# A mixture-of-experts feed-forward: expert weights fetched tile by tile from DRAM by SyncE, in place of a preload and copies by VectorE

## The chip, the cores and the metric

One core of a Trainium2 chip. The metric is the device time of one execution in microseconds (us). A core has TensorE (PE, matmuls; PEld are its weight loads), VectorE (DVE), ScalarE (ACT), GpSimd (POOL) and SyncE (SP), which here only issues DMAs; 16 DMA engines serve the queues. Each engine runs its own instructions in order and waits on semaphores.

## The reference

Two layers over x of 2 x 1024 tokens, 128 wide. Each normalises x, computes an attention `s` and a feed-forward `g`, and adds `s * silu(g)`. Layer 0 has one head and 48 experts that choose tokens. Layer 1, in which the change lies:

```python
xn = _layernorm(x)
s = _L1_attn_ref(xn, ...)        # 16 heads of 8, causal, latent k and v
# its feed-forward
eid = argmax(x @ centroids.T)    # one of 8 experts for each token
alpha = sigmoid(sum(x * centroids[eid]))
xln = layernorm(x) * ln_g[eid] + ln_b[eid]
for e in range(8):
    h = relu(xln @ w1[e] + b1[e])            # 128 -> 512
    ffn += onehot[:, e] * (h @ w2[e] + b2[e])  # 512 -> 128
out = x + alpha * ffn
x = x + s * silu(out)
```

## The kernel before

**Attention of layer 1.** The 16 heads of two batches make 8 groups `g` of 4 heads. Each group has 12 steps (`NSTEP`) of 4 key blocks' scores: `score` (TensorE into `pT` or `pS`), exponentials `exps1` (ScalarE, L1638), `weigh` (TensorE into `pM`). The row maxima are computed ahead by 24 `unit`s a group: TensorE makes split-bf16 scores in `pS` (L845, L848), VectorE reduces them to `negm` (L1328, L1332), `split_m` splits them into three bf16 parts, `turn_m` turns them, `rows_m` copies them to `mrows` (L1355). SyncE stores these to `m_scr` (L421), waits for the landing and reads them back as rows 72 to 74 of the group's q stack (L423, `store_m`). The first score of a group waits for that. The stacks themselves, split q and k, are loaded by six DMAs a group (`load_stack`, L409, 192 KB each) out of `q_scr` and `k_scr`, three groups resident in a ring in `w1r`.

**Feed-forward of layer 1.** Tokens are sorted by expert: `route_a` and `sort_stage` on VectorE make `pos` (the place of each token) and `tile_e` (the expert of each of the 23 sorted tiles, `NSORT`). GpSimd scatters the normalised tokens to `xs_rows` (semaphore `s_pos`). From step `FFN0` = 11 on, one tile takes three steps: `sub` 0 turns it (TensorE L901), then ScalarE scales it (L1658); `sub` 1 is the first matmul (L905), bias (VectorE L1439) and relu; `sub` 2 the second (L911) and its bias (VectorE L1447), after which `s_fce` counts the tile as finished and SyncE stores it (L448). SyncE loads the tiles three ahead (L434, L445; the buffer is `y_sb` in the profile's names).

**Weights.** SyncE preloads w1, w2 and b2 of all 8 experts to `wall`, which lies in `mem1` (4.5 MB, ten DMAs). For each tile VectorE reads the expert's number into a register and copies that expert's weights into one of two buffers of `w_tile` (in `s_sb`), `b2_tile` and `s_tile`; this is `fetch_w`. Tiles 0 and 1 are fetched at steps 9 and 10, tile j+1 when `sub` is 0 for tile j. `s_wj` counts the copies. `smallW` holds b1, ln_g and ln_b of each expert as six columns.

All orders are written out by hand in one loop over the steps for each engine; nothing is scheduled by a tool. The lines in SyncE's order just around the change:

```python
            store_m(0)
            sp.wait_ge(sm["s_pos"], 16 * NT)
            for j in range(3):
                sp.dma_start(xs_in[:, j % 4, :], xs_t[:, j, :]).then_inc(s_xsl[j % 4], 16)
            for n in range(NG * NSTEP + 2):
```

## Time and profile before

| | us |
|---|---|
| median of 3 runs | 628.88 (628.68 to 635.64) |
| profiled execution, span | 628.4 |
| TensorE busy | 523.0 (83%) |
| VectorE busy | 402.8 (64%) |
| ScalarE busy | 319.0 (51%) |
| GpSimd busy | 165.9 (26%) |

The span runs from the first to the last instruction of one execution; of that execution there is no other time than its span, 0.5 us under the median. Layer 0 ends at about 196 us, layer 1's first score starts at 310 us, its sorted feed-forward runs from 348 to 577 us, and the kernel ends at 628 us. The busy shares are averages over stages with different limits; which wait ends last is read from the stretch in question.

### The profile page before, as it was taken

Reading aid. Unit: us, or ns where it says so; the run is one execution under the profiler, and the core shown is the slowest. Engines: PE = TensorE matmul, PEld = TensorE weight load, DVE = VectorE, ACT = ScalarE, POOL = GpSimd, SP = SyncE. Lnnn points to the kernel's source line nnn. Section 1 sums busy time; section 2 is a strip of 40 time slices with the busy share of each in tenths; the row PEclk is TensorE's granted clock in tenths of the full one; section 3 lists DMA queues with packets and bytes.
Section 4 is the critical chain, followed back from the end, with each engine's and each line's share of the span. In section 5 each row is a group of like instructions: output and inputs, shape, how many; then the busy total and the mean of one; then the engine's idle time right before and its main releaser. Section 6 shows DMA issues by size and latency. Waiting matters only on the chain. (4 is left out here: it accounts for less than half of the span.)

```text
span 628.4 us, 10229 instructions
## 1 busy us (share of the span) xinstructions
PE 523.0 (83%) x3597; PEld 297.1 (47%) x3597; DVE 402.8 (64%) x840; ACT 319.0 (51%) x622; POOL 165.9 (26%) x183
## 2 busy tenths in 40 slices
PE   3988859899983064597699999999999999999893
PEld 3556648556552023173233555545555455564321
DVE  6389934244441778169867878778777787875135
ACT  2443434454431164334057576666666667666663
POOL 2000001268884424001155202112021110211663
PEclk9999979999997575755579999999999999999986
DMA  4999930199335972121101101201112011000112
GB/s 124 291 282 143 235 86 8 55 223 217 43 44 93 313 201 108 67 110 80 56 26 55 67 27 36 79 13 67 37 29 81 16 59 44 17 6 13 27 39 71
DMA packets 100424, 56.34 MB, mean 90 GB/s; under 512 B 29924, under 2 KB 95742, under 8 KB 99198
## 3 DMA queue, kind: packets, MB, share of 16 engines
q1 hardware_dynamic: 95126, 50.45, 30.7%
q0 software_dynamic: 5248, 5.25, 5.1%
q8 instruction: 29, 0.48, 0.3%
q14 instruction: 21, 0.17, 0.1%
HBM read 40.38 MB, written 15.27 MB: 89 GB/s over the span
## 5 line engine op out<-in xcount | busy, mean ns | idle before, releaser
L1638 ACT ACTIVATE qk_mem<-pT 128x512 f32<-128x512 f32 (+3 forms) x320 | 147.8, 493 | 113.4 <-PE pT L870 107.9
L1332 DVE TENSOR_REDUCE negm<-pS 128x1 f32<-128x640 f32 (+3 forms) x128 | 128.8, 1020 | 24.4 <-PE pS L848 23.0
L845 PE MATMUL pS<-w1r 72*128 72x512 bf16 (+3 forms) x384 | 109.2, 361 | 10.1 <-DMA w1r<-k_scr 6.6
L870 PE MATMUL pT<-w1r 75*128 75x512 bf16 (+3 forms) x320 | 102.4, 336 | 3.8 <-DMA w1r<-m_scr 1.9
L558 POOL TENSOR_SCALAR_AFFINE_SELECT qk_mem<-qk_mem 128x512 f32<-128x512 f32 x64 | 42.7, 667 | 220.9 <-ACT qk_mem L1638 193.8
L885 PE MATMUL pM<-qk_mem,xnT 128*32 128x512 f32 (+3 forms) x768 | 83.6, 506 | 6.0 <-ACT qk_mem L1638 2.5
L1328 DVE TENSOR_REDUCE negm<-pS 128x2 f32<-128x256 f32 (+1 forms) x64 | 52.4, 819 | 13.3 <-PE pS L848 13.2
L848 PE MATMUL pS<-causal,identb 128*128 128x128 bf16 x256 | 58.3, 237 | 0.0
L845 PEld LDWEIGHTS pS<-w1r 72*128 72x128 bf16 x384 | 38.4, 107 | 29.6 <-DMA w1r<-k_scr 7.5
L496 POOL DMA_INDIRECT mem<-xn_rows,g_idx x24 | 23.6, 984 | 108.3 <-DVE s_idx L1212 101.3
L870 PEld LDWEIGHTS pT<-w1r 75*128 75x128 bf16 x320 | 32.4, 103 | 36.6 <-ACT qk_mem L1638 23.4
L508 POOL DMA_INDIRECT acc_rows<-y_sb,s_idx x24 | 37.9, 1577 | 21.8 <-DVE y_sb L1239 15.1
L848 PEld LDWEIGHTS pS<-causal,identb 128*128 128x128 bf16 x256 | 27.0, 106 | 23.4 <-issue 7.1
L1513 ACT ACTIVATE mem<-pS,nbias 128x1024 f32<-128x1024 f32 x16 | 17.9, 1117 | 30.6 <-DVE nbias L1164 30.6
L648 PE MATMUL pS<-qk_mem 128*128 128x512 f32 x64 | 31.0, 611 | 0.9 <-DVE v_sb L1138 0.9
L706 PE MATMUL pS<-w1r,xgT 128*64 128x512 f32 x96 | 30.1, 613 | 0.9 <-DVE xgT L1233 0.9
L1629 ACT ACTIVATE qk_mem<-pS 128x1024 f32<-128x1024 f32 (+3 forms) x32 | 23.8, 785 | 13.3 <-PE pS L870 12.9
L1439 DVE TENSOR_TENSOR hg<-pH,s_tile 128x512 f32<-128x512 f32 x23 | 15.9, 692 | 22.1 <-PE pH L905 22.1
L885 PEld LDWEIGHTS pM<-qk_mem,xnT 128*32 128x32 f32 x768 | 15.9, 108 | 28.7 <-issue 17.2
L658 PE MATMUL pT<-ident,mem 128*128 128x128 f32 x128 | 18.1, 287 | 13.6 <-ACT mem L1513 13.6
L911 PEld LDWEIGHTS pH<-s_sb,hg 128*128 128x128 f32 x184 | 22.3, 191 | 14.4 <-issue 14.4
L905 PEld LDWEIGHTS pH<-xlT,s_sb 128*128 128x128 f32 x184 | 22.3, 191 | 12.9 <-issue 12.9
(278 smaller groups left out, 852.3 us busy)
## 6 DMA issues: line engine op xcount, KB each, us to landing
w1r<-in_L_ffn_W_dram SPq DMA_DIRECT2D x24, 512.0 KB, 5.2
w1r<-q_scr SPq DMA_DIRECT2D x24, 192.0 KB
w1r<-k_scr SPq DMA_DIRECT2D x24, 192.0 KB
acc_rows<-s_sb SPq DMA_DIRECT2D x4, 1024.0 KB, 10.1
w1r<-acc_rows SPq DMA_DIRECT2D x16, 256.0 KB, 5.1
w2s<-in_L_ffn_W_dram SPq DMA_DIRECT2D x4, 768.0 KB, 13.1
mem<-in_L_ffn_w_dram SPq DMA_DIRECT2D x1, 2048.0 KB, 10.0
mem<-in_L_ffn_w_dram SPq DMA_DIRECT2D x8, 256.0 KB, 6.5
```

The source lines that it names most:

```text
L508: pool.indirect_dma_start(out=acc_rows, out_offset=bass.IndirectOffsetOnAxis(ap=s_idx[:, p:p + 1], axis=0), in_=y_sb[:, p % 4, :], in_offs ...
L558: pool.affine_select(out=blk_, in_=blk_, compare_op=ALU.is_ge, fill=0.0, base=0, pattern=[[0, GH], [1, P]], channel_multiplier=-1).then_in ...
L648: last = nc.tensor.matmul(pS[:, i % 2, h * 512:h * 512 + 512], qT[:, i * P:i * P + P], kT[:, b * S + h * 512:b * S + h * 512 + 512], start ...
L706: last = nc.tensor.matmul(pS[64 * e:64 * e + 64, p % 2, 0:512], xgT[:, p % 2, 64 * e:64 * e + 64], w1r[:, p % RING, NS * e:NS * e + NS, :] ...
L845: last = nc.tensor.matmul(pS[:, u % 2, at:at + w], stack(0, g)[0:KQ, h, qt * P:qt * P + P], stack(1, g)[0:KQ, h, k0:k0 + w], start=True, s ...
L848: last = nc.tensor.matmul(pS[:, u % 2, at + w - P:at + w], identb[:, :], causal[:, :], start=False, stop=True)
L870: nc.tensor.matmul(bank, stack(1, g)[0:KM, j, kt * P:kt * P + P], stack(0, g)[0:KM, j, q0:q0 + cols], start=True, stop=True).then_inc(sm[" ...
L885: last = nc.tensor.matmul(pM[32 * j:32 * j + 32, q0 - qc * 512:q0 - qc * 512 + cols], v_ext[:, g % 2, kt, j, :], pr1[:, n % 2, j, 0:cols], ...
L1328: nc.vector.tensor_reduce(negm[:, j:j + 2, qt], pS[:, u % 2, :].rearrange("p (a k) -> p a k", a=2)[:, :, 0:keys], AX.X, ALU.max, negate=Tr ...
L1332: nc.vector.tensor_reduce(negm[:, j, qt:qt + 1], pS[:, u % 2, 0:keys], AX.X, ALU.max, negate=True).then_inc(sm["s_um"], 1)
L1629: nc.scalar.activation(pr1[:, n % 2, 2 * a:2 * a + 2, 0:cols], pS[:, a, :].rearrange("p (j q) -> p j q", j=2)[:, :, 0:cols], ACT.Exp, scal ...
L1638: nc.scalar.activation(pr1[:, n % 2, j, 0:cols], pT[:, j % 2, 0:cols], ACT.Exp, scale=SC1).then_inc(sm["s_e1"], 1)
```

## The change

`wall` and its ten loads go, and `mem1` shrinks to what its other users need. The three small vectors of each expert, `smallW`, are stored once to a new DRAM array `small_rows` [8, 128, 6]. `fetch_w` goes from VectorE. In its place SyncE has `load_expert(j)`: it reads the tile's expert from `tile_e` into a register and issues four DMAs with that register in their addresses (3 KB, 256 KB, 256 KB, 64 KB) into the same two buffers. Tiles 0 and 1 are loaded behind the wait for the sorted rows, tile j+2 behind the store of tile j. ScalarE waits for all four DMAs (64 counts of `s_wl`) ahead of the first use.

```diff
--- before.py
+++ after.py
@@ -87,6 +87,7 @@
         m_scr = nc.dram_tensor("m_scr", [NG, 3 * GH * BT, P], bf16, kind="Internal").ap()
         xs_rows = nc.dram_tensor("xs_rows", [NSORT * P, D], fp32, kind="Internal").ap()
         ys_rows = nc.dram_tensor("ys_rows", [NSORT * P, D], fp32, kind="Internal").ap()
+        small_rows = nc.dram_tensor("small_rows", [E1, P, FC + 2], fp32, kind="Internal").ap()
 
 
         ident = sb("ident", [P, P])
@@ -110,7 +111,7 @@
         bqk = sb("bqk", [P, 2])
         bvo = sb("bvo", [P, 2, D])
         zeros = s_sb
-        mem1 = sb("mem1", [P, E1 * (2 * F1 + D)])
+        mem1 = sb("mem1", [P, 5 * S + NP * D])
         logits = mem1[:, 0:S]
         top_v = sb("top_v", [P, CAP])
         top_i = sb("top_i", [P, CAP], u32)
@@ -170,7 +171,6 @@
         cenT = sb("cenT", [P, E1])
         small_in = sb("small_in", [6 * E1, D])
         smallT = sb("smallT", [P, 6 * E1])
-        wall = mem1[:, :].rearrange("p (e n) -> p e n", e=E1)
         w_tile = s_sb[:, :, :].rearrange("p t d -> p (t d)").rearrange("p (a n) -> p a n", a=2)
         b2_tile = sb("b2_tile", [P, 2, D])
         s_tile = sb("s_tile", [P, 2, 6])
@@ -242,11 +242,11 @@
                  "s_wtr s_wt s_xtr s_xt s_joined s_joined_out s_lg s_lgc s_pj s_pje_a s_pje_v "
                  "s_S s_max s_nm s_exp s_tr s_ev s_pv s_ri s_fin "
                  "s_t1 s_t2 s_t3 s_tf s_hb s_sl s_we s_wn s_ctr s_cc s_so "
-                 "s_k1 s_w1load s_b1load1 s_cload s_wall s_xs0 s_silu s_x1 s_af s_rt s_oh s_rk s_rkc "
+                 "s_k1 s_w1load s_b1load1 s_cload s_xs0 s_silu s_x1 s_af s_rt s_oh s_rk s_rkc "
                  "s_q1 s_q1e s_la s_lae s_kk s_kke s_vv s_v1e s_cp s_sub s_scr "
                  "s_u s_um s_msp s_mt s_mte s_mrow s_s1 s_e1 s_sel s_pv1 s_ace s_tr1 s_rd1 s_nrm s_ve_b "
-                 "s_pos s_te s_wj s_fa s_fae s_fb s_fbe s_relu s_fc s_fce s_al s_als s_gate "
-                 "s_fin2 s_perm s_btr s_bte s_mscr s_ot s_ote s_pj1 s_fin1 s_vz s_vo s_smw s_lnb "
+                 "s_pos s_te s_fa s_fae s_fb s_fbe s_relu s_fc s_fce s_al s_als s_gate "
+                 "s_fin2 s_perm s_btr s_bte s_mscr s_ot s_ote s_pj1 s_fin1 s_vz s_vo s_smw s_smr s_lnb "
                  "s_xgt s_xge s_h s_hr s_ht s_hbias s_gelu s_y s_ysc s_accz s_sum s_sum_pool s_out").split()
         sm = {n: sem(n) for n in names}
         s_x = [sem(f"s_xin{c}") for c in range(4)]
@@ -256,6 +256,7 @@
         s_stk = [sem(f"s_stk{i}") for i in range(3)]
         s_ysd = [sem(f"s_ysd{i}") for i in range(2)]
         s_xsl = [sem(f"s_xsl{i}") for i in range(4)]
+        s_wl = [sem(f"s_wl{i}") for i in range(2)]
         block = ctx.enter_context(nc.Block())
 
         x_t = x_dram.rearrange("b (t p) d -> p (b t) d", p=P)
@@ -382,13 +383,6 @@
             for c in range(4):
                 for j in range(NACC):
                     sp.dma_start(accs[:, j, 4 * c:4 * c + 4, :], acc_t[:, j, 4 * c:4 * c + 4, :]).then_inc(s_x[c], 16)
-            w1f = a["L1_ffn_w1"].rearrange("e d f -> d e f")
-            w2f = a["L1_ffn_w2"].rearrange("e (c p) d -> p e c d", p=P)
-            sp.dma_start(wall[:, :, 0:F1], w1f).then_inc(sm["s_wall"], 16)
-            for e in range(E1):
-                sp.dma_start(wall[:, e, F1:2 * F1].rearrange("p (c d) -> p c d", d=D), w2f[:, e, :, :]).then_inc(sm["s_wall"], 16)
-            sp.dma_start(wall[:, :, 2 * F1:2 * F1 + D], a["L1_ffn_b2"].partition_broadcast(P)).then_inc(sm["s_wall"], 16)
-
             def load_stack(g):
                 b, g4 = g // (NG // B), g % (NG // B)
 
@@ -423,13 +417,33 @@
                 sp.dma_start(stack(0, g)[KQ:KM, :, :].rearrange("p j t -> p (j t)"),
                              m_scr[g].rearrange("(a n) q -> a (n q)", a=3)).then_inc(sm["s_mrow"], 16)
 
+            def load_expert(j):
+
+                if j >= 2:
+                    sp.wait_ge(sm["s_fce"], j - 1)
+                e = sp.value_load(tile_e[0:1, j:j + 1], min_val=0, max_val=E1 - 1)
+                sp.dma_start(s_tile[:, j % 2, :],
+                             small_rows[bass.ds(e, 1), :, :].rearrange("a p c -> p (a c)")).then_inc(s_wl[j % 2], 16)
+                sp.dma_start(w_tile[:, j % 2, 0:F1],
+                             a["L1_ffn_w1"][bass.ds(e, 1), :, :].rearrange("a d f -> d (a f)")).then_inc(s_wl[j % 2], 16)
+                sp.dma_start(w_tile[:, j % 2, F1:2 * F1].rearrange("p (c d) -> p c d", d=D),
+                             a["L1_ffn_w2"][bass.ds(e, 1), :, :].rearrange("a (c p) d -> p (a c) d", p=P)).then_inc(s_wl[j % 2], 16)
+                sp.dma_start(b2_tile[:, j % 2, :],
+                             a["L1_ffn_b2"][bass.ds(e, 1), :].to_broadcast([P, D])).then_inc(s_wl[j % 2], 16)
+
             store_parts(0)
             load_stack(0)
             store_parts(1)
             load_stack(1)
             load_stack(2)
+            sp.wait_ge(sm["s_smw"], 3)
+            sp.dma_start(small_rows.rearrange("e p c -> p e c"), smallW[:, :, :]).then_inc(sm["s_smr"], 16)
             store_m(0)
+            sp.wait_ge(sm["s_te"], 3)
+            sp.wait_ge(sm["s_smr"], 16)
             sp.wait_ge(sm["s_pos"], 16 * NT)
+            load_expert(0)
+            load_expert(1)
             for j in range(3):
                 sp.dma_start(xs_in[:, j % 4, :], xs_t[:, j, :]).then_inc(s_xsl[j % 4], 16)
             for n in range(NG * NSTEP + 2):
@@ -446,6 +460,8 @@
                 if sub == 2:
                     sp.wait_ge(sm["s_fce"], j + 1)
                     sp.dma_start(ys_rows[j * P:j * P + P, :], ys_sb[:, j % 2, :]).then_inc(s_ysd[j % 2], 16)
+                    if j + 2 < NSORT:
+                        load_expert(j + 2)
             for c in range(NC):
                 name, done = DONE[c]
                 sp.wait_ge(sm[name], done)
@@ -1354,24 +1370,6 @@
                     dve.wait_ge(sm["s_mscr"], 16 * g)
                 nc.vector.tensor_copy(mrows[:, :], pH[:, :].bitcast(bf16)[0:3 * GH * BT, 0:P]).then_inc(sm["s_mte"], 1)
 
-            def fetch_w(j):
-                if j >= 2:
-
-                    dve.wait_ge(sm["s_fc"], j - 1)
-                    dve.wait_ge(sm["s_fae"], j - 1)
-                    dve.wait_ge(sm["s_fbe"], j - 1)
-                    dve.wait_ge(sm["s_fce"], j - 1)
-                if j == 0:
-                    dve.wait_ge(sm["s_te"], 3)
-
-                    dve.wait_ge(sm["s_pos"], 16 * NT)
-                    dve.wait_ge(sm["s_wall"], 16 * (2 + E1))
-                    dve.wait_ge(sm["s_smw"], 3)
-                e = dve.value_load(tile_e[0:1, j:j + 1], min_val=0, max_val=E1 - 1)
-                nc.vector.tensor_copy(w_tile[:, j % 2, :], wall[:, bass.ds(e, 1), 0:2 * F1].rearrange("p a n -> p (a n)")).then_inc(sm["s_wj"], 1)
-                nc.vector.tensor_copy(b2_tile[:, j % 2, :], wall[:, bass.ds(e, 1), 2 * F1:2 * F1 + D].rearrange("p a n -> p (a n)")).then_inc(sm["s_wj"], 1)
-                nc.vector.tensor_copy(s_tile[:, j % 2, :], smallW[:, bass.ds(e, 1), :].rearrange("p a n -> p (a n)")).then_inc(sm["s_wj"], 1)
-
             def add_bias(c):
                 dve.wait_ge(sm["s_pj1"], c + 1)
                 if c == 0:
@@ -1458,13 +1456,6 @@
                     unit(u)
                 if (n + 4) % NSTEP == 0 and (n + 4) // NSTEP < NG:
                     rows_m((n + 4) // NSTEP)
-                if n == FFN0 - 2:
-                    fetch_w(0)
-                if n == FFN0 - 1:
-                    fetch_w(1)
-                j, sub = ffn_part(n)
-                if sub == 0 and 1 <= j and j + 1 < NSORT:
-                    fetch_w(j + 1)
                 for c in range(NC - 1):
                     if n == NG * NSTEP - 6 + 2 * c:
                         weigh_experts(c)
@@ -1651,7 +1642,7 @@
                 j, sub = ffn_part(n - 1)
                 if sub == 0:
                     act.wait_ge(sm["s_fa"], j + 1)
-                    act.wait_ge(sm["s_wj"], 3 * j + 3)
+                    act.wait_ge(s_wl[j % 2], 64 * (j // 2 + 1))
                     if j:
                         act.wait_ge(sm["s_fb"], j)
```

SyncE's order behind the stack loads of group 2, before. `m_scr` is the scores' maxima, `y_sb<-xs_rows` a sorted tile.

```order
L409 DMA w1r<-k_scr 24x1x4096
L421 DMA m_scr<-mrows 96x128 [waits s_mte]
L423 DMA w1r<-m_scr 3x4096 [waits s_mscr]
L434 DMA y_sb<-xs_rows 128x128 [waits s_pos]
L434 DMA y_sb<-xs_rows 128x128 x2
L421 DMA m_scr<-mrows 96x128 [waits s_mte]
L423 DMA w1r<-m_scr 3x4096 [waits s_mscr]
```

The same place of the changed kernel, first its beginning:

```order
L403 DMA w1r<-k_scr 24x1x4096
L440 DMA small_rows<-smallW 128x8x6 [waits s_smw]
L415 DMA m_scr<-mrows 96x128 [waits s_mte]
L417 DMA w1r<-m_scr 3x4096 [waits s_mscr]
L424 TENSOR_LOAD tile_e [waits s_pos,s_smr,s_te]
L424 ISA x2
```

Then, behind the first load of an expert, the second and what follows it:

```order
L424 TENSOR_LOAD tile_e
L424 ISA x2
L425 ISA
L425 DMA s_tile<-small_rows 128x6
L427 ISA
L427 DMA s_sb<-in_L_ffn_w_dram 128x512
L429 DMA s_sb<-in_L_ffn_w_dram 128x4x128
L431 ISA
L431 DMA b_tile<-in_L_ffn_b_dram 128x128
L448 DMA y_sb<-xs_rows 128x128 x3
L415 DMA m_scr<-mrows 96x128 [waits s_mte]
L417 DMA w1r<-m_scr 3x4096 [waits s_mscr]
```

The small store has come ahead of the first store of maxima, and two loads of experts ahead of the first three tiles and of the maxima of group 1.

SyncE's order at steps 22 to 25, where group 4's stack is loaded, before:

```order
L448 DMA ys_rows<-ys_sb 128x128 [waits s_fce]
L445 DMA y_sb<-xs_rows 128x128 [waits s_fa]
L409 DMA w1r<-q_scr 24x1x4096 [waits s_s1,s_scr]
L409 DMA w1r<-k_scr 24x1x4096
L409 DMA w1r<-q_scr 24x1x4096
L409 DMA w1r<-k_scr 24x1x4096
```

And of the changed kernel:

```order
L462 DMA ys_rows<-ys_sb 128x128 [waits s_fce]
L424 TENSOR_LOAD tile_e [waits s_fce]
L424 ISA x2
L425 ISA
L425 DMA s_tile<-small_rows 128x6
L427 ISA
L427 DMA s_sb<-in_L_ffn_w_dram 128x512
L429 DMA s_sb<-in_L_ffn_w_dram 128x4x128
L431 ISA
L431 DMA b_tile<-in_L_ffn_b_dram 128x128
L459 DMA y_sb<-xs_rows 128x128 [waits s_fa]
L403 DMA w1r<-q_scr 24x1x4096 [waits s_s1,s_scr]
```

One load of an expert now stands between the tile's store and the stack load, and the next one stands behind it.

VectorE's order at step 20, before (`negm` is a unit's reduction, `mrows` the row copy):

```order
L1355 COPY mrows<-pH 96x128 [waits s_mscr,s_mt]
L1370 TENSOR_LOAD tile_e [waits s_fbe,s_fce,s_fae,s_fc]
L1370 ISA x2
L1371 ISA
L1371 COPY s_sb<-mem 128x1024
L1372 ISA
L1372 COPY b_tile<-mem 128x128
L1373 ISA
L1373 COPY s_tile<-smallW 128x6
L1328 TENSOR_REDUCE negm<-pS 128x2 [waits s_u]
```

And of the changed kernel:

```order
L1348 TENSOR_REDUCE negm<-pS 128x1 [waits s_u]
L1371 COPY mrows<-pH 96x128 [waits s_mscr,s_mt]
L1344 TENSOR_REDUCE negm<-pS 128x2 [waits s_u]
L1348 TENSOR_REDUCE negm<-pS 128x1 [waits s_u]
L1437 TENSOR_TENSOR hg<-pH,s_tile 128x512 [waits s_fc,s_fb]
```

The copies are gone and the reductions close up.

## Rows read from the trace of the kernel before

**Rows 1.** Stretches: us, then busy time and instructions of PE, PEld, DVE, ACT, POOL; clock; DMA.

```profile
360.00:380.00 20.00, 19.79 (x147) 10.42 (x140) 15.94 (x29) 13.32 (x26) 1.64 (x2) 1.00 0.09 32
380.00:400.00 20.00, 19.53 (x164) 11.05 (x161) 15.51 (x28) 12.47 (x34) 4.16 (x7) 1.00 0.17 57
```

**Rows 2.** Waits, 340 to 560 us: engine, line, waited for, total, times, longest.

```profile
PEld pT L870 <- ACT qk_mem L1638: 15.9, 48, 0.8
...
PEld pH L901 <- DVE mrows L1355: 4.2, 5, 0.8
...
PEld pS L845 <- DVE negm L1332: 0.6, 2, 0.4
```

**Rows 3.** Groups by line, VectorE's copies: count, busy us, mean ns, idle before.

```profile
L1371 DVE COPY s_sb<-mem 128x1024 f32 x23 | 17.5, 762 | 0.1
...
L1372 DVE COPY b_tile<-mem 128x128 f32 x23 | 7.2, 312 | 0.0
...
L1373 DVE COPY s_tile<-smallW 128x6 f32 x23 | 3.7, 160 | 0.0
```

**Rows 4.** Timeline of SyncE's issues at the preload: start, us, line.

```profile
212.48 11.84 SPq L389 DMA_DIRECT2D mem<-in_L_ffn_w_dram  x8
...
230.11 0.34 SPq L416 DMA_DIRECT2D q_scr<-w2s  x1
```

**Rows 5.** A stretch, and the timeline around the first maxima.

```profile
302.00:304.00 2.00, 0.70 (x4) 0.43 (x5) 1.73 (x10) 0.00 (x0) 0.00 (x0) 0.50 0.18 74
...
303.93 0.33 SPq L421 DMA_DIRECT2D m_scr<-mrows  x1
...
308.23 0.25 SPq L423 DMA_DIRECT2D w1r<-m_scr  x1
...
310.44 0.59 PE L870 MATMUL pT<-w1r 75*128 75x512 bf16 x1 [1.92 <-DMA w1r<-m_scr]
```

**Rows 6.** The page's DMA queues: packets, MB, share of 16 engines.

```profile
q1 hardware_dynamic: 95126, 50.45, 30.7%
q0 software_dynamic: 5248, 5.25, 5.1%
```

**Rows 7.** VectorE's sequencer in the fetches: ns shortest, median, longest.

```profile
L1370 DVEq TENSOR_LOAD <-tile_e x23: 300/307/554, 342.7 to 557.2; - x23
L1370 DVEq FUSED_REGOPS  x23: 190/190/206, 343.3 to 557.5; - x23
...
L1372 DVEq FUSED_REGOPS  x23: 57/57/57, 343.8 to 557.9; - x23
```

**Rows 8.** Timeline of SyncE behind the sorted rows, and TensorE's first score of step 12.

```profile
339.87 1.49 SPq L434 DMA_DIRECT2D y_sb<-xs_rows  x3
341.63 0.32 SPq L421 DMA_DIRECT2D m_scr<-mrows  x1
343.11 0.25 SPq L423 DMA_DIRECT2D w1r<-m_scr  x1
...
348.18 0.38 PE L870 MATMUL pT<-w1r 75*128 75x512 bf16 x1
```

**Rows 9.** Group 4's stack load, the landing behind it, and tile 6's first use.

```profile
387.66 0.71 SPq L409 DMA_DIRECT2D w1r<-q_scr  x1
...
DMA to landing us min/median/max: 9.0/9.0/9.0
...
409.57 0.45 ACT L1658 ACTIVATE xlT<-pH,s_tile 128x128 f32<-128x128 f32 x1
...
411.04 1.16 PE L905 MATMUL pH<-xlT,s_sb 128*128 128x128 f32 x8
```

**Rows 10.** Stretches at the end of the preload: columns as in the first group.

```profile
226.00:228.00 2.00, 2.00 (x5) 0.55 (x4) 0.64 (x1) 1.99 (x4) 0.00 (x0) 0.91 1.22 290
...
230.00:232.00 2.00, 0.00 (x0) 0.00 (x0) 1.85 (x3) 1.97 (x4) 0.00 (x0) 1.00 0.35 132
...
234.00:236.00 2.00, 0.88 (x2) 0.00 (x0) 1.97 (x3) 1.05 (x2) 2.00 (x1) 0.50 0.00 0
```

## The prediction

> **What bounds the kernel now.** The change touches the second layer's sorted feed-forward, so I first read the table of stretches over the loop that holds it. From 340 to 560 us two rows alternate with a period of 40 us (12 steps of 3.33 us): TensorE is busy 19.79 and 19.53 us of 20, VectorE 15.94 and 15.51, at full granted clock [rows 1]. Idle matmul time is 0.68 us in 40, so 3.7 us over the 5.5 periods. TensorE sets the pace; VectorE has a fifth of its time left. The table of waits for the same stretch agrees: the weight loads of the scores wait 15.9 us for ScalarE's exponentials, 4.2 us for VectorE's row copies, and only 0.6 us for its reductions [rows 2]. What the change takes from VectorE is therefore mostly free time; what it puts on SyncE's queue must be read for deadlines, since a stall of a TensorE that is 98% busy is not made good later.
>
> **Removed on VectorE.** For each of 23 sorted tiles three copies: 762 + 312 + 160 ns, 28.4 us in all [rows 3]. The order shows them with nothing in their place. Of TensorE's waits, they could shorten the 0.6 us and a little of the 4.2 us; the copies do not stand just ahead of the row copy that is waited for. I take -0.5 us. Bounds: 0, and -3.7 us, all of TensorE's idle time of the stretch.
>
> **Removed on SyncE.** The preload: eight issues of w2 take 11.84 us from 212.48 us, with w1 ahead and b2 behind. SyncE's next work is the first store of the split q at 230.11 us, and for that it waits for ScalarE's copy [rows 4]. The DMAs ahead of the preload in the queue are not touched by it. So this gives nothing: the w2 issues end at 224.3 us, one issue follows, and some 5 us of waiting come behind it, which hide all of it. Bounds: 0 and nothing either way.
>
> **Added: the store of the small vectors.** It is issued once VectorE has made smallW, well before the first score maxima are ready, when SyncE is idle, but the queue is not. From 302 to 304 us the DMA engines are at a mean share of 0.18 with 74 GB/s [rows 5]: the stack loads of q and k are all that is in flight, and 0.18 of 16 is 3 engines, working alone. The store of the score maxima, issued at 303.93 us, lands only 4.3 us later (its read-back is issued at 308.23), the read-back lands 2.2 us after that, and TensorE starts the first score at 310.44 after 1.92 us of idle that this DMA ends [rows 5]. Here the path runs through the queue. The new store has 128 x 8 = 1024 rows of 24 B, 64 for each engine, and stands between the stack loads and the store of the maxima. A packet of this queue takes, by the page, 30.7% x 16 x 628.4 us / 95126 = 32 ns; one of the software queue 98 ns [rows 6]. So 64 x 32 ns = **+2.1 us** on the path. Bounds: 0 (the rows are smaller than the mean packet and may overlap) and 64 x 98 ns = 6.3 us. I take 2.1, as the new store is on the queue of the first number.
> The Trainium skill has a rule for why three engines work alone ("DMA: Bandwidth & Descriptors", section "Why a DMA increments its semaphore by 16 and not by 1"): a DMA runs on the largest number of engines up to 16 that divides the slowest dimension of both sides, and q and k are read as 3 x 8 rows, so 3. The trace agrees with 0.18 of 16. The same rule puts the expert loads (128 rows) on all 16, the three busy ones among them.
>
> **Added: load_expert on SyncE.** Its cost L: on VectorE's sequencer the register read took 307 ns, the arithmetic behind it 190 ns, and each address 57 ns [rows 7]: 0.31 + 0.19 + 3 x 0.06 = 0.67 us. Then four issues. Three issues of such a size took 1.49 us together, 0.50 each [rows 8]: 2.0 us, and 0.1 us between. **L = 2.8 us**. Bounds: four issues at 0.32 us, as the store of the maxima takes [rows 8], make 2.0 us; with w2 at 11.84 / 8 = 1.48 us, as in the preload [rows 4], it is 3.8 us.
> The skill's "DMA: Bandwidth & Descriptors", section "Latency and other measured facts", has about 600 ns as the least a register read takes; the row shows 307 on VectorE, and by the page's figure L would be 3.1 us.
>
> *The first two.* They stand behind the wait for the sorted rows, which ends at 339.87 us, and ahead of three tile loads (1.49 us) and the store of the maxima of group 1, issued at 341.63 before, its read-back at 343.11 [rows 8]. Now SyncE gets to that store at 339.87 + 2 x 2.8 + 1.49 = 347.0; it lands 1.5 us later, as before; the read-back takes the 2.2 us of above: 350.7 us. TensorE wants it for step 12 at 348.18 us [rows 8]. Before there was a margin of 2.9 us; now a stall of **+2.5 us**. Low, with L at 2.0: 0.9 us. High, with L at 3.8 and the store landing after 4.3 us as in [rows 5]: 2.5 + 2.0 + 2.8 = 7.3 us. The first tile load is issued at about 345.5 instead of 339.87 and is wanted near 348 us: covered, by under a microsecond.
>
> *The other 21.* Each follows the store of a finished tile and has until ScalarE's activation two tiles later, some 10 us. Alone it needs L and, at the rate given below, 2.0 us for its bytes, about 5 us. In four places it is not alone: groups 4 to 7 have their stack loads issued one step ahead of the load for tiles 6, 10, 14 and 18. Before, the stack load started at 387.66 us and the tile store issued behind it at 396.7 landed 9.0 us later, at 405.7, since the three engines were full until then [rows 9]. Now load_expert(5) comes ahead and moves the stack load by L: 408.5. Tile 6's own weights, 580 KB, need 2.0 us at the 290 GB/s of [rows 10] behind it, and the tail of the load ahead of the stack I put at 0.5 us of its 2.0: landed at 411.0. ScalarE's activation ran at 409.57 and takes 0.45 us; TensorE needs it at 411.04 [rows 9]. So it is done at 411.4, 0.4 us late, four times: **+1.6 us**. Bounds: 0, and with L = 3.8 and both loads in full, 405.7 + 3.8 + 4.0 + 0.45 - 411.04 = 2.9 us, four times 11.6 us. Group 3's stack load has no load_expert right ahead of it and keeps its place. The stores of the maxima at steps 20, 32 and so on wait L longer, with a margin like the 2.9 us above plus the time for which they waited for VectorE anyway: no cost, but at most 1 us each if L is 3.8.
>
> **Sum.** -0.5 + 0 + 2.1 + 2.5 + 1.6 = +5.7 us. The span of the profiled execution is 628.4 us, 0.5 under the median of 628.88; I add the sum to the median: **634.6 us**. Everything low: 2.8 us faster, 626. Everything high: 25 us slower, 654; that all three ends meet is unlikely.
>
> **Rivals.**
> Hidden, 0.25: issues of 0.32 us, small rows that pass beside others, no late weights. Then the 0.9 us of the first stall stands against VectorE's relief: 625 to 630 us. For it speaks that most margins are a few microseconds and the sizes small; against it the 1.92 us in [rows 5], where the queue is already what TensorE waits for.
> Weights late in every group, 0.20, on the other side of the 2% line: one mechanism, the loads for tiles 6, 10, 14 and 18 behind the stack loads on three engines. It decides from a landing later than 410.6 us (in the times of before), that is from L above about 2.4 us with the tail of 0.5. At L = 3.8 and the load ahead in full it costs 11.6 us, and the same L gives 4.5 us in the first stall: with 2.1 and -0.5 that is +17.7, 646.6 us. Half way is 641. For it speaks the 9.0 us landing; against it, issues of 128 rows that took no more than 0.50 us with a free queue.
> The clock, 0.07, within the forecast's upper part: after 2 us without a matmul from 230 us on, the granted clock was 0.50 at 234 to 236, where it was 0.91 to 1.00 before [rows 10]; the stall at step 12 is of that length. If TensorE then ran at half clock for some 6 us, 3 us are lost: 637.6.
> Much faster, 0.03: that VectorE's 28.4 us were on the path in a way the waits hide. At most the 3.7 us of idle contradict it; over 2% would need 12.6.
> The forecast itself, 0.45: 630 to 641 us.
>
> **How the numbers follow.** Two per cent, about what a measurement of this kernel can tell from no change, is 616.3 and 641.5 us. Slower by more: most of the late weights and a little of the clock, 0.20. Faster by more: 0.03. Within: 0.77. The range takes in the hidden case down to 626 and the late weights to 646; outside lie about 1 in 10 below and 1 in 10 above.
>
> **What would show it.** The preload's issues are gone and the first store of q still stands near 230 us. The first score starts near 312.5 instead of 310.44, with a longer idle ended by the read-back. SyncE's issues of one load_expert span 2.8 us; two of them stand ahead of group 1's store; TensorE's wait for that read-back at step 12 is a new row of about 2.5 us. ScalarE's activation of tiles 6, 10, 14, 18 waits for a weight DMA. VectorE falls from 15.5 to 15.9 us to about 13.5 to 14 us in 20. It is wrong if the period of 40 us itself moves by more than 1 us, if the small store lands without delaying the maxima, or if an issue with an address from a register costs SyncE much more than 0.5 us.

## The result, and the profile after

| | us | of the kernel before |
|---|---|---|
| before, median of 4 runs in the same comparison | 630.71 (628.68 to 635.64) | 1 |
| changed, median of 4 runs | 645.53 (643.48 to 648.16) | 1.0215 [1.0146, 1.0283] |
| forecast | 634.6 (626 to 646) | |

By the ratio the changed kernel is slower by about 13.5 us; the interval reaches from 1.46% to 2.83%, so it is slower beyond doubt, and whether by more than 2% is not decided. The ratios leave out executions that ran in a disturbed state, the medians and ranges do not. The measured time lies inside the range of the forecast by half a microsecond only, and 11 us above the value forecast as likeliest. Of these 11 us, 1.8 are the base: the forecast added its sum to 628.88 us, and the kernel before took 630.71 here. The profiled execution of the changed kernel took 643.48 us, the fastest of its four; its span is 641.8 us, 13.4 above the 628.4 of before. Those 13.4 us are what can be followed line by line.

To see where they arise I read, in both timelines, when the same piece of work starts, on TensorE but for the first and the last row. A difference that stays the same from one row to the next means that nothing happened between them.

| start of | before | after | difference | new since the row above |
|---|---|---|---|---|
| first store of the split q (SyncE) | 230.11 | 232.64 | 2.5 | 2.5 |
| first score | 310.44 | 314.26 | 3.8 | 1.3 |
| turn of tile 0 | 348.01 | 352.27 | 4.3 | 0.4 |
| turn of tile 1 | 358.48 | 368.36 | 9.9 | 5.6 |
| turn of tile 2 | 367.91 | 377.79 | 9.9 | 0.0 |
| turn of tile 6 | 407.83 | 417.71 | 9.9 | 0.0 |
| turn of tile 7 | 419.06 | 430.80 | 11.7 | 1.9 |
| turn of tile 11 | 458.98 | 471.31 | 12.3 | 0.6 |
| turn of tile 15 | 498.89 | 512.77 | 13.9 | 1.5 |
| turn of tile 19 | 538.81 | 553.76 | 14.9 | 1.1 |
| turn of tile 22 | 567.49 | 582.44 | 14.9 | 0.0 |
| end of the span | 628.4 | 641.8 | 13.4 | -1.5 |

The first 2.5 us arise ahead of everything the change touches; over the profiled executions below this start lies between 230 and 235 us whatever the kernel, so I take them as spread between executions. The last row is spread too: before had a granted clock of 0.61 and 0.54 between 598 and 602 us, after kept 1.00 in the same piece. Between the two lie 12.4 us: 1.3 + 0.4 + 5.6 + 5.1. The 0.4 are not clear of spread: from the first score to the turn of tile 0, executions with and without the change take 37.0 to 38.1 us.

**VectorE.** The page's first line, and stretches of the loop (us, then busy time and instructions of PE, PEld, DVE, ACT, POOL; clock; DMA), which answer to [rows 1]:

```profile
PE 525.3 (82%) x3597; PEld 299.0 (47%) x3597; DVE 382.7 (60%) x771; ACT 319.4 (50%) x622; POOL 163.9 (26%) x183
```

```profile
380.00:400.00 20.00, 19.92 (x148) 10.30 (x147) 13.87 (x23) 12.24 (x29) 2.88 (x5) 1.00 0.19 53
400.00:420.00 20.00, 19.40 (x159) 11.24 (x162) 13.98 (x21) 13.07 (x30) 2.54 (x4) 1.00 0.39 122
420.00:440.00 20.00, 18.14 (x138) 9.46 (x139) 12.48 (x21) 11.17 (x26) 2.77 (x5) 1.00 0.28 82
```

VectorE has 13.9 us of work in 20 where it had 15.5 to 15.9, as forecast, and over the whole span 382.7 us instead of 402.8. That is 20.1 us less and not the 28.4 us of the forecast: 28.4 is the sum of the copies' durations [rows 3], and on VectorE each copy starts before the one ahead of it has ended. From tile 2 to tile 6 TensorE nevertheless advances at exactly the old pace: 39.92 us in both kernels. The third stretch is the new one: TensorE is busy 18.14 us only.

**The small store.** Timeline of SyncE and of the first score (start, us, line), and the landing of the store of the small vectors:

```profile
291.56 0.39 SPq L440 DMA_DIRECT2D small_rows<-smallW  x1
...
306.57 1.08 SPq L415 DMA_DIRECT2D m_scr<-mrows  x1
...
312.06 0.25 SPq L417 DMA_DIRECT2D w1r<-m_scr  x1
...
314.26 0.59 PE L886 MATMUL pT<-w1r 75*128 75x512 bf16 x1 [3.12 <-DMA w1r<-m_scr]
...
DMA to landing us min/median/max: 20.3/20.3/20.3
```

Its issue at 291.56 is free, but it lands 20.3 us later, at 311.9, together with the store of the maxima, which SyncE issued at 306.57. The records of the DMA packets show why: 832 of its 1024 rows move at 292 to 293 us, and the last 192, three times 64, start between 310.3 and 310.9, as the last 8 KB rows of the stack loads end. The store of the maxima, which follows these rows on the same three engines, takes 5.5 us to its read-back where it took 4.3 [rows 5], and TensorE's wait is 3.12 instead of 1.92 us.

**load_expert at the start.** SyncE's timeline from the first issue on, TensorE's two waits, and then the register reads:

```profile
344.41 0.38 SPq L425 DMA_DIRECT2D s_tile<-small_rows  x1
...
347.15 0.34 SPq L425 DMA_DIRECT2D s_tile<-small_rows  x1
...
349.08 1.38 SPq L448 DMA_DIRECT2D y_sb<-xs_rows  x3
350.51 0.43 SPq L415 DMA_DIRECT2D m_scr<-mrows  x1
...
352.27 0.30 PE L917 MATMUL pH<-ident,y_sb 128*128 128x128 f32 x1 [0.76 <-DMA y_sb<-xs_rows]
352.72 0.29 SPq L417 DMA_DIRECT2D w1r<-m_scr  x1
...
355.20 0.39 PE L886 MATMUL pT<-w1r 75*128 75x512 bf16 x1 [2.63 <-DMA w1r<-m_scr]
```

```profile
L424 SPq TENSOR_LOAD <-tile_e x23: 263/287/487, 343.4 to 571.7; - x23
```

From the first load's first issue to the second's are 347.15 - 344.41 = 2.74 us: that is L. TensorE then waits twice where it did not wait at all in [rows 8]: 0.76 us for a tile of sorted rows and 2.63 us for the maxima of step 12. What follows is dearer than the waits. The stretches behind them (columns as above):

```profile
352.00:354.00 2.00, 0.30 (x1) 0.14 (x1) 0.01 (x1) 0.00 (x0) 0.00 (x0) 1.00 0.10 22
354.00:356.00 2.00, 0.80 (x5) 0.45 (x6) 0.00 (x0) 0.37 (x1) 0.00 (x0) 0.91 0.22 45
356.00:358.00 2.00, 2.00 (x8) 0.78 (x6) 1.36 (x2) 1.17 (x3) 0.00 (x0) 0.50 0.19 74
...
360.00:362.00 2.00, 2.00 (x9) 1.22 (x9) 0.69 (x1) 0.49 (x1) 0.00 (x0) 0.50 0.19 82
362.00:364.00 2.00, 1.92 (x13) 1.19 (x11) 1.64 (x4) 1.21 (x3) 0.00 (x0) 0.88 0.18 78
```

After 1.10 us of matmuls in 4 us the granted clock goes to 0.50 (1.2 GHz of 2.4) and is back at 364. From the turn of tile 0 to that of tile 1 TensorE takes 5.6 us longer than before. Only the second wait, 2.63 us, lies in that piece; 3.0 us are left for the slow clock.

**The weights behind the stack loads.** SyncE's timeline around group 4's stack load (its six issues run to 404.84; the first stands here), and tile 6's first use; then two landings, of the tile store issued at 406.61 and of b2 over all 23 loads, and two stretches at that place:

```profile
400.38 0.80 SPq L403 DMA_DIRECT2D w1r<-q_scr  x1
...
406.61 0.34 SPq L462 DMA_DIRECT2D ys_rows<-ys_sb  x1
407.93 0.36 SPq L425 DMA_DIRECT2D s_tile<-small_rows  x1
...
409.48 5.38 SPq L431 DMA_DIRECT2D b_tile<-in_L_ffn_b_dram  x1
414.91 2.20 SPq L459 DMA_DIRECT2D y_sb<-xs_rows  x1
...
422.20 0.46 ACT L1649 ACTIVATE xlT<-pH,s_tile 128x128 f32<-128x128 f32 x1 [2.65 <-DMA b_tile<-in_L_ffn_b_dram]
422.81 1.13 PE L921 MATMUL pH<-xlT,s_sb 128*128 128x128 f32 x8 [1.81 <-ACT xlT L1649]
...
DMA to landing us min/median/max: 13.8/13.8/13.8
...
DMA to landing us min/median/max: 2.9/3.4/12.6
...
418.00:420.00 2.00, 1.97 (x16) 0.87 (x17) 1.26 (x2) 1.19 (x2) 0.00 (x0) 1.00 0.38 118
420.00:422.00 2.00, 0.99 (x8) 0.09 (x8) 0.69 (x1) 0.00 (x0) 0.00 (x0) 1.00 0.97 285
```

The load's four DMAs were issued from 407.93 on, ten microseconds ahead of tile 6's turn at 417.71. They stand behind the stack load, whose 8 KB rows move three at a time, the last until 419.8 us; the tile store behind it lands 13.8 us after its issue, at 420.4. Then what is queued drains at 285 GB/s, the next tile's load (issued from 418.36 on) with it, and b2 lands 12.6 us after its issue began, at 422.1. One issue, that of b2, itself holds SyncE for 5.38 us. The waits of 340 to 600 us (columns as in [rows 2]) have it four times, once for each of the tiles 6, 10, 14 and 18:

```profile
ACT xlT L1649 <- DMA b_tile<-in_L_ffn_b_dram: 8.3, 4, 2.6
...
PE pH L921 <- ACT xlT L1649: 4.9, 4, 1.8
PEld pH L917 <- DVE mrows L1371: 4.2, 5, 0.8
```

ScalarE waits 8.3 us in four places and TensorE 4.9 us behind it; TensorE's 4.2 us for the row copies are as large as before [rows 2], so even the wait that the removed copies might have shortened has not moved.

### The profile page after: what moved, and what is told of

Same layout as the page of the kernel before. It is cut to its first block and busy times, and to the rows that moved or that the text cites. A ratio compares the mean times of both kernels' runs of the same rounds, so it can differ in the third digit from the quotient of the medians.

```text
span 641.8 us, 10294 instructions
## 1 busy us (share of the span) xinstructions
PE 525.3 (82%) x3597; PEld 299.0 (47%) x3597; DVE 382.7 (60%) x771; ACT 319.4 (50%) x622; POOL 163.9 (26%) x183
## 5 line engine op out<-in xcount | busy, mean ns | idle before, releaser
L574 POOL TENSOR_SCALAR_AFFINE_SELECT qk_mem<-qk_mem 128x512 f32<-128x512 f32 x64 | 40.8, 637 | 233.5 <-ACT qk_mem L1629 208.0
L1437 DVE TENSOR_TENSOR hg<-pH,s_tile 128x512 f32<-128x512 f32 x23 | 15.9, 692 | 31.6 <-PE pH L921 31.6
L921 PE MATMUL pH<-xlT,s_sb 128*128 128x128 f32 x184 | 27.4, 294 | 4.9 <-ACT xlT L1649 4.9
L1620 ACT ACTIVATE qk_mem<-pS 128x1024 f32<-128x1024 f32 (+3 forms) x32 | 23.8, 785 | 11.7 <-PE pS L886 11.3
L901 PEld LDWEIGHTS pM<-qk_mem,xnT 128*32 128x32 f32 x768 | 15.9, 108 | 28.8 <-issue 18.1
```

The source lines that it names most:

```text
L574: pool.affine_select(out=blk_, in_=blk_, compare_op=ALU.is_ge, fill=0.0, base=0, pattern=[[0, GH], [1, P]], channel_multiplier=-1).then_in ...
L901: last = nc.tensor.matmul(pM[32 * j:32 * j + 32, q0 - qc * 512:q0 - qc * 512 + cols], v_ext[:, g % 2, kt, j, :], pr1[:, n % 2, j, 0:cols], ...
L921: last = nc.tensor.matmul(pH[:, c * P:c * P + P], w_tile[:, j % 2, c * P:c * P + P], xlT[:, :], start=True, stop=True)
```

## Experiments

Each ratio is to runs of the kernel before on the same chip in the same batch. Of the profiled executions I give the same marks as in the table above, so that one term can be read apart from the others.

**1. The small store behind the first maxima.** The store and the wait for smallW go behind store_m(0) on SyncE:

```diff
-            sp.wait_ge(sm["s_smw"], 3)
-            sp.dma_start(small_rows.rearrange("e p c -> p e c"), smallW[:, :, :]).then_inc(sm["s_smr"], 16)
             store_m(0)
+            sp.wait_ge(sm["s_smw"], 3)
+            sp.dma_start(small_rows.rearrange("e p c -> p e c"), smallW[:, :, :]).then_inc(sm["s_smr"], 16)
```

> The store of the small vectors stands behind the store and read-back of the first maxima instead of ahead. Theory (it delays the first maxima by its 64 small rows on each busy engine): the store of the maxima lands 4.3 us after its issue again, not 5.5, and TensorE's idle before the first score is near 1.9 us, not 3.1; the rest as in the change, so about 1.2 us under it, some 642 to 644 us. Rival (the longer landing has another cause): idle stays at 3.1 us.

Measured: 645.34 us (638.94 to 646.89, 4 runs), ratio 1.0178 [1.0079, 1.0277]; span of the profiled execution 645.0 us. The waits (the second row holds the first score's, 2.1 us, and step 12's, 2.2), and two stretches later on, of TensorE alone:

```profile
ACT xlT L1649 <- DMA b_tile<-in_L_ffn_b_dram: 9.0, 4, 2.7
...
PE pT L886 <- DMA w1r<-m_scr: 4.3, 2, 2.2
...
542.00:544.00 2.00, 0.37 (x4) 1.00 0.93 295
...
546.00:548.00 2.00, 2.00 (x8) 0.50 0.00 0
```

The term itself is confirmed: from the first q store to the first score take 80.55 us, 80.33 before and 81.62 in the changed kernel. So moving the store gives back 1.1 us at that place. The other traces agree: with the store ahead of the maxima (numbers 2, 3 and 6) that way takes 81.2 to 81.7 us, without it (numbers 4 and 5) 80.2 to 80.4. The total missed the 642 to 644 us expected, because the same execution lost more elsewhere: at tile 18 the late weights left TensorE 0.37 us of work in 2, the clock went to 0.50, and from tile 18 to tile 19 it took 17.8 us instead of the 11.2 of before. From tile 0 to tile 1 it took 16.9 us, 6.4 more than before with a wait of 2.2 us: there the clock cost 4.2 us. What a late weight costs is thus not a fixed sum; in some places of some executions the clock is added.

**2. The first two expert loads early.** w_tile moves out of s_sb, which is busy until the sorted rows are stored, into mem1, which the smaller preload has left free; the loads then stand ahead of the wait for the sorted rows:

```diff
-        w_tile = s_sb[:, :, :].rearrange("p t d -> p (t d)").rearrange("p (a n) -> p a n", a=2)
+        w_tile = mem1[:, 0:2 * 2 * F1].rearrange("p (a n) -> p a n", a=2)
...
-            sp.wait_ge(sm["s_pos"], 16 * NT)
             load_expert(0)
             load_expert(1)
+            sp.wait_ge(sm["s_pos"], 16 * NT)
```

> The two weight buffers lie in mem1 instead of s_sb, so tiles 0 and 1 are loaded right behind the first maxima and no longer between the sorted rows and group 1's maxima. Theory (the place in SyncE's queue makes the stall at step 12, and the stall makes the clock fall): no DMA wait at step 12, no stretch at clock 0.50 behind it, 5.6 us less between tiles 0 and 1 and 0.4 less before: about 637 to 639 us. ScalarE still waits for weights at tiles 6, 10, 14 and 18. Rival (the stall costs only its 2.6 us, the clock falls for another reason): 3 us less only.

Measured: 641.06 us (634.52 to 649.82, 4 runs), ratio 1.0143 [1.0037, 1.0249]; span 632.8 us. SyncE behind the sorted rows, the turn of tile 0 and step 12's first score directly behind it, and the waits that are left:

```profile
342.12 1.73 SPq L448 DMA_DIRECT2D y_sb<-xs_rows  x3
343.89 0.43 SPq L415 DMA_DIRECT2D m_scr<-mrows  x1
345.53 0.29 SPq L417 DMA_DIRECT2D w1r<-m_scr  x1
...
350.17 0.33 PE L917 MATMUL pH<-ident,y_sb 128*128 128x128 f32 x1
...
350.34 0.38 PE L886 MATMUL pT<-w1r 75*128 75x512 bf16 x1
...
ACT xlT L1649 <- DMA b_tile<-in_L_ffn_b_dram: 7.0, 4, 2.0
PE pH L921 <- ACT xlT L1649: 3.7, 4, 1.2
```

The read-back is 4.8 us ahead again, neither wait nor slow clock follows, and tile 0 to tile 1 takes 10.5 us (10.5 before, 16.1 in the changed kernel). So the two waits and the clock behind them go away with the place of the first two loads. The buffers moved in the same edit, but the weights that came late from elsewhere stay late: tile 1 to tile 22 takes 212.8 us against 209.0. The ratio's interval is too wide to tell the total from the changed kernel's.

**3. Four buffers.** As 2, with four weight buffers: tiles 0 to 3 loaded early, and then always the weights of four tiles ahead instead of two:

```diff
-                    if j + 2 < NSORT:
-                        load_expert(j + 2)
+                    if j + 4 < NSORT:
+                        load_expert(j + 4)
```

> As early_two, with four buffers, four tiles loaded early and each later load four tiles ahead. Theory (the loads of tiles 6, 10, 14, 18 are late because they stand behind a stack load on three engines): with two tiles more time no activation waits for a weight DMA, 5.1 us less than early_two; 631 to 634 us. Rival (SyncE's own time is what is short): the stack loads or the maxima become late instead and it stays near 638.

Measured: 632.0 us (628.92 to 638.5, 10 runs), ratio 1.0002 [0.9956, 1.0049]; span 633.1 us. Of the waits for DMAs from 300 us on one is left:

```profile
PE pT L888 <- DMA w1r<-m_scr: 3.3, 1, 3.3
```

Tile 1 to tile 22: 209.0 us, as before. The weights still land late behind a stack load (longest 12.6 us from issue), but nobody is waiting. All of the loss but the small store's is gone (the row left is the first score's wait), and in the total that is no longer visible.

**4. What VectorE's copies cost before.** The kernel before, with the copies of expert weights left out from tile 2 on (most of the sorted feed-forward then uses the weights of the first two tiles):

```diff
-                if sub == 0 and 1 <= j and j + 1 < NSORT:
-                    fetch_w(j + 1)
...
-                    act.wait_ge(sm["s_wj"], 3 * j + 3)
+                    act.wait_ge(sm["s_wj"], min(3 * j + 3, 6))
```

> The kernel before, with only tiles 0 and 1 fetched by VectorE; the other 21 tiles use those two buffers' weights, so most of the feed-forward's output is of the wrong expert. It prices VectorE's copies alone: 26 us of busy time gone. Theory (VectorE's time is free, TensorE sets the 40 us period): 0 to 0.5 us less than before, the period unchanged. Rival (the copies hold TensorE up a little each): up to 3.7 us less.

Measured: 631.84 us (629.35 to 639.17, 10 runs), ratio 1.0000 [0.9951, 1.0049]; tile 1 to tile 22: 209.0 us. The page's first line:

```profile
PE 520.6 (83%) x3597; PEld 297.0 (47%) x3597; DVE 384.3 (61%) x777; ACT 318.9 (51%) x622; POOL 163.9 (26%) x183
```

The durations left out add up to 21 x 1.23 = 26 us; VectorE's busy time falls by 18.5 us, from 402.8, since the copies overlap. That is worth nothing, within some 3 us by the totals and exactly in the pace of the loop. It is nearly all that the change takes from this engine.

**5. Both repairs together**, 3 and 1:

> early_four and small_late together: the small store behind the first maxima, four buffers in mem1, four tiles early. Theory (three causes and nothing else make the change slower): the kernel before, to within 1 us, 628 to 631 us; the period of 40 us unchanged. Rival (more DMA traffic in the loop costs something spread over all steps): 2 us or more above.

Measured: 631.98 us (629.69 to 640.63, 12 runs), ratio 1.0001 [0.9981, 1.002]. First-score wait 1.9 us, tile 1 to tile 22 209.0 us. Every term of the sum is back at zero, and so is the total, within 0.2%: the change with its side effects removed takes the time of the kernel before.

**6. The preload put back.** The changed kernel, with the old preload issued as before and read by nobody:

> The changed kernel with the preload of all weights put back, unread. Theory (the preload was hidden): same as the change, 643 to 646 us, first store of q at the same distance from the end of layer 0's scatter. Rival (its 4.5 MB took bandwidth or SyncE's time on the path): slower by 1 us or more.

Measured: 643.76 us (641.61 to 652.6, 4 runs), ratio 1.0203 [1.014, 1.0266], as the changed kernel without it; the first q store stands at 231.22 us, among the 230 to 235 of the other traces. That the preload is gone is worth nothing within some 4 us by the totals, and nothing visible at the place where it would show. All its waits for DMAs from 300 us on:

```profile
ACT xlT L1658 <- DMA b_tile<-in_L_ffn_b_dram: 6.9, 4, 2.0
PE pT L895 <- DMA w1r<-m_scr: 2.9, 1, 2.9
```

The second row is the first score's. Step 12 has no wait at all here, though SyncE's order is that of the changed kernel, and tile 0 to tile 1 takes 10.5 us. In this execution TensorE stayed at half clock until 342 us and came to step 12 some 7 us later, so the maxima were there in time. The 5.6 us of the changed kernel's trace are therefore not lost in every execution; what the longer half clock costs in their place is told at the end.

**7 and 8. Why the queue is full.** A stack load reads q or k as 3 x 8 rows and runs at a mean share of 0.18 [rows 5]. I cut each such DMA into three of 8 rows, in the kernel before (7) and on top of 5 (8):

```diff
-                        part = (q_scr[b, x, g4].unsqueeze(0).to_broadcast([3, DH, GH * S]), k_scr[b, :, g4])[side]
-                        sp.dma_start(stack(side, g)[rows, :, :].rearrange("p j t -> p (j t)"),
+                        for y in range(3):
+                            r8 = slice(rows.start + DH * y, rows.start + DH * y + DH)
+                            part = (q_scr[b, x, g4], k_scr[b, y, g4])[side]
+                            sp.dma_start(stack(side, g)[r8, :, :].rearrange("p j t -> p (j t)"),
```

> The kernel before with each stack load of 24 rows issued as three of 8 rows, 18 DMAs a group. Theory (a load of 3 x 8 rows runs on three engines, one of 8 rows on eight): the DMA share while only stack loads run rises from 0.18 to about 0.5, the first stack lands 5 to 9 us sooner, the idle of TensorE before its first unit (6.6 us) and before the first score (1.9) mostly go: 618 to 625 us. Rival (the loads are bound by something else, rows of 8 KB or SyncE): share stays at 0.2, and 18 issues make it slower.

> all_three with the split stack loads. Theory: the same gain as split_before has, so within 1 us of split_before; SyncE has four weight DMAs and 18 stack DMAs but time for both. Rival (SyncE becomes the bound): 3 us or more above split_before.

Measured: 630.88 us (618.92 to 637.27, 10 runs) beside 631.62 of before, and 630.08 us with a ratio of 0.9997 [0.9966, 1.0029] on top of 5. The 618 to 625 us expected did not come. The first one's ratio, 0.9843 [0.9758, 0.9927], rests on two of its ten runs; I draw nothing from it. A stretch of stack loads alone in the kernel before, and then in the split one:

```profile
296.00:300.00 4.00, 3.88 (x13) 1.07 (x12) 4.00 (x11) 0.00 (x0) 0.00 (x0) 0.50 0.19 80
```

```profile
296.00:300.00 4.00, 3.87 (x15) 1.29 (x14) 4.00 (x11) 0.00 (x0) 0.00 (x0) 0.50 0.54 78
```

The share triples, the bytes per second stay, and the first unit of maxima starts 30.6 us after the first q store instead of 31.9. So the number of engines was not what limited these loads; my reading of 0.18 as "three engines, so slow" was only half of it.

**9 to 11. The rows spread over the partitions.** The same cut, but with the eight rows nine partitions apart instead of next to each other. Rows of q and k move in the same way, so the product is the same:

```diff
-                            r8 = slice(rows.start + DH * y, rows.start + DH * y + DH)
+                            r8 = slice(3 * x + y, KQ, 9)
```

> As split_before, 18 stack loads of 8 rows a group, but the rows of one DMA go to partitions nine apart instead of to eight neighbours (q and k alike, so the product is the same). The split alone left the rate near 80 GB/s with the DMA share up from 0.18 to 0.54. Theory (the eight busy engines wait on the neighbouring partitions they all write): the rate at the same share rises to 150 GB/s or more, the first stack lands 6 to 10 us sooner: 619 to 626 us. Rival (the limit is in the source rows or in SyncE's issues): 80 GB/s as before and 629 to 632 us.

> The changed kernel with these spread stack loads and nothing else. Theory (the late weights of tiles 6, 10, 14, 18 come from stack loads that occupy their engines for some 17 us): with stack loads done in half the time no activation waits for weights, the stall at step 12 stays; 5 us less than the change from that and more from the first stack. Rival (the weights are late for SyncE's sake): ScalarE still waits some 8 us for them.

> all_three with the spread stack loads. Theory: equal to spread_before within 1 us, both under the kernel before. Rival: 22 DMAs for each tile with a stack load are too many for SyncE and it is slower than spread_before by 2 us or more.

| kernel | us | ratio |
|---|---|---|
| before, spread | 628.04 (622.32 to 633.05, 12 runs) | 0.9927 [0.9878, 0.9976] |
| changed, spread, nothing else | 630.46 (628.0 to 637.67, 10 runs) | 0.9983 [0.995, 1.0017] |
| 5, spread | 627.37 (623.16 to 634.31, 12 runs) | 0.9919 [0.9878, 0.996] |

A stretch of stack loads in the first of them, and SyncE's issues of one side:

```profile
280.00:284.00 4.00, 3.74 (x15) 1.83 (x15) 3.69 (x9) 2.24 (x6) 1.85 (x2) 0.50 0.34 98
...
251.27 1.89 SPq L411 DMA_DIRECT2D w1r<-q_scr  x3
```

98 GB/s, with the engines at 0.34: now they are idle two thirds of the time. The 150 GB/s or more that I expected are missed, and so is the rival's 80. One issue takes 1.89 / 3 = 0.63 us and carries 64 KB, which makes 100 GB/s; the issues follow each other without a gap, so SyncE's issuing is the new limit. The first unit starts 28.4 us after the first q store instead of 31.9, and the first score 73.2 us after it instead of 80.3. Of these 7.1 us, 5.5 are left at the end of this trace's span, counted from the same q store; the totals gain 0.7%.

The second row of the table is the sharpest test of the disputed term. This kernel is the changed one in every respect but the stack loads, with load_expert still two tiles ahead and the first two still behind the sorted rows. Of the weights its waits from 300 us on have one row:

```profile
ACT xlT L1651 <- DMA b_tile<-in_L_ffn_b_dram: 0.3, 1, 0.3
```

8.3 us in four places have become 0.3 in one, and tile 1 to tile 22 takes 209.0 us. So the weights were late because of the stack loads ahead of them: with these loads quicker and load_expert unchanged, they are in time. In this execution the stall at step 12 is missing too; TensorE ran at half clock until about 334 us there and gave SyncE time, so, as in number 6, it says nothing about that term.

The first and the third are under both kernels of the study, by 0.7% and 0.8% under the one before, and do not differ from each other: with the stack loads spread, fetching from DRAM four tiles ahead and copying by VectorE again cost the same.

## Why the prediction came out 11 us low

The places that the prediction named are the ones where time was lost, and the waits came about as it described them. What it had wrong are the prices of three terms, one of which left out the clock.

| term | forecast | measured |
|---|---|---|
| VectorE relieved | -0.5 (0 to -3.7) | 0.0: pace of tiles 2 to 6 equal; copies left out 1.0000 |
| preload removed | 0 | 0: put back, 1.0203 against 1.0215 |
| small store | +2.1 (0 to 6.3) | +1.3, by the move of that store 1.1 |
| L, no term by itself | 2.8 (2.0 to 3.8) | 2.74 |
| first two loads, step 12 | +2.5 (0.9 to 7.3) | +5.6: 2.6 of waiting, 3.0 of clock |
| late weights, tiles 6, 10, 14, 18 | +1.6 (0 to 11.6) | +5.1 |
| sum | +5.7 | +12.0, and 0.4 ahead of tile 0 |

**The step that failed** is the sizing of two terms, the first two loads (2.5 us, measured 5.6) and the late weights (1.6 us, measured 5.1), and not L. That the time still fell inside the range is in part luck: the upper bound of 646 had been drawn from the late weights' rival, with 11.6 us for them, and the time came near it by another sum.

*First two loads.* From the end of the wait for the sorted rows (the register read at 343.4 us) to the start of step 12's score there are 11.8 us, forecast 10.8: the store of the maxima needed 2.2 us to its read-back instead of 1.5, the read-back 2.5 instead of 2.2. Of those 11.8 us, 8.3 had been free before [rows 8]; that makes 3.5 us of waiting, and 3.4 are seen, in two pieces: 0.76 us ahead of the turn of tile 0, where the cover of "under a microsecond" that I gave the first tile load was no cover, and 2.63 us behind it, nearly the 2.5 forecast. The other 3.0 us between tile 0 and tile 1 are the clock, which stood among the rivals with a chance of 0.07 and a price of just 3 us, and not in the sum. [rows 10] showed a fall after 2 us without a matmul, the forecast itself held a stall of 2.5 us, and the two should have been put together: a forecast that contains the cause must contain the effect.

*Late weights.* The forecast had the stack load end at 408.5 us (times of before), and tile 6's weights at 411.0. In the trace the store behind the stack load lands at 420.4 us, which is 410.5 in times of before, and the weights land at 422.1, or 412.2. The bytes took 1.7 us, near the 2.0 forecast, but the stack load itself ended 2.0 us later than forecast. That is the size of the expert load ahead of it in full, for which I had put 0.5 us and which runs on the same three engines among others: in the packet records the 8 KB rows run freely only from about 403 us on, when the rows of that expert load have gone. The four latenesses are 1.9 + 0.6 + 1.5 + 1.1 = 5.1 us instead of four times 0.4. The condition for the rival "weights late in every group" was met, a landing after 410.6, at L = 2.74 and not only at 3.8; its 646.6 us was the closest of all cases to the 645.5 measured, though for half of it the reason was another: it had 11.6 us of late weights and no clock, the chip had 5.1 and a clock that fell. The forecast's own landing, 411.0 at L = 2.8, was already past that threshold, and 0.20 was too low a chance.

*Small store.* The mechanism held, 64 rows on each of the three busy engines, but I priced them at the mean packet's 32 ns. In the packet records they take 9 ns each, 0.6 us for 64: the rows of 24 B are cheaper than the mean packet, as the lower bound had allowed for. The delay of 1.1 us is larger than these 0.6; where the rest arises stays open.

*L.* The Trainium skill ("DMA: Bandwidth & Descriptors", section "Latency and other measured facts") gives about 600 ns as the least a register read takes. On SyncE it took 287 ns in the median of 23, like the 307 on VectorE, so here the measurement decides and L came out by the row.

*What the totals say.* Of the profiled difference 12.0 us are traced to the change, and the ratio, 1.0215, makes 13.5 us. The experiments close the sum from the other side: four buffers alone bring the ratio to 1.0002, with the store moved as well to 1.0001. What stays open is how the loss divides in the executions without a trace. Number 1 shows that the clock can fall at a late weight too, number 6 that the stall at step 12 can be absent while the clock comes back 17 us later than in the changed kernel's trace, so the parts need not be the same each time.

## What to carry to other kernels

Work taken off an engine is worth what TensorE waited for it, and here that was nothing: 21 of the 23 tiles' copies left out changed no time. Work put on a queue that other transfers share is priced by what already stands in it, and by who waits behind, so a load with a deadline belongs several tiles ahead when a long transfer may come before it: two tiles ahead cost 5.1 us, four cost none. Where a forecast contains a stall of TensorE, look in the rows for one of that length, and put into the sum what the clock did behind it: here 3.0 us behind a wait of 2.6.

## What the runs showed of the hardware

**A DMA on all engines is as late as its fullest engine.** Behind a stack load on three engines, b2 landed 12.6 us after its issue (median of all 3.4), and one issue was held for 5.38 us (median 0.36), while from 412 to 420 us the mean share of the engines was 0.2 to 0.4. In the packet records the 8 KB rows of a stack load move three at a time. This is what the rule of the Trainium skill that the prediction used for the engine count ("DMA: Bandwidth & Descriptors", section "Why a DMA increments its semaphore by 16 and not by 1") comes to for a neighbour in the queue.

**Engines do not add where rows land next to each other.** 24 rows on three engines, share 0.19, gave 80 GB/s; three DMAs of 8 rows, share 0.54, gave 78; 8 rows nine partitions apart gave 98 at a share of 0.34, with SyncE's issues as the limit. That the place of the rows in SBUF is the cause is shown by the pair that differs in it alone (numbers 7 and 9); what in the chip does it was not tried. The spread form is also dearer to issue, 0.63 us instead of 0.97 / 3 = 0.32.

**The clock comes back early or late.** In every trace TensorE is at 0.50 around 300 us. In nine of the thirteen traces it is back at 1.00 by 318 to 326 us, and from the first score to the turn of tile 0 take 37.0 to 38.1 us; in the other four it stays at 0.50 until 334 to 345, and they take 44.7 to 45.3. The row of the kernel before, and then number 5's profiled execution, which is of the late kind:

```profile
322.00:324.00 2.00, 1.14 (x10) 0.56 (x7) 1.92 (x3) 0.38 (x1) 0.49 (x1) 1.00 0.10 33
```

```profile
322.00:326.00 4.00, 4.00 (x16) 0.99 (x16) 2.25 (x2) 0.89 (x3) 2.40 (x3) 0.50 0.87 249
...
344.00:348.00 4.00, 3.97 (x22) 1.42 (x21) 1.96 (x2) 2.41 (x5) 0.08 (x1) 0.88 0.24 66
```

These 7 us are nearly half of the spread of one kernel between its runs (before: 627 to 643 us), and larger than any single term of this study. The kernel before has no trace of the late kind; that its slower executions are of it fits their mean granted clock (0.898 at a span of 625.7 us, 0.875 at 641.1), but is not shown. A single run of this kernel decides nothing below that size.
